# Moving half-finished one-hot words from ScalarE and VectorE to GpSimd in a recommender kernel, with five more filler matmuls

## The chip, the cores and the metric

The kernel runs on all 8 cores of one Trainium2 chip. Each core computes 128 of the 1,024 batch rows, and every core reads all the weights itself; the cores do not talk to each other. The metric is the device time in microseconds (us) of the slowest core.

## The reference

Each user has 200 history item numbers (0 means "no item") and 50 retrieved item numbers out of 12,500. The part that matters:

```python
mask = (sequence_ids != 0)[..., None]
gathered = item_embeddings[jnp.clip(sequence_ids - 1, 0)]
pooled = jnp.where(mask, gathered, 0.0).sum(axis=1) / jnp.maximum(mask.sum(axis=1), 1)
user_rep = pooled @ W_rec.T + b_rec
retrieved = item_embeddings[retrieved_indices].mean(axis=1)
gate = jax.nn.sigmoid(jnp.concatenate([user_rep, retrieved], axis=1) @ gate_W.T + gate_b)
fused = gate * user_rep + (1.0 - gate) * retrieved
logits = fused @ proj_W.T + proj_b
```

The embedding table is 12,500 x 512 in float32, the projection 512 x 12,500.

## The kernel before

**Gathering by counting.** No row is gathered. The kernel first counts, for each of its 128 batch rows, how often each item number occurs, and then multiplies these counts with the whole embedding table. A count table of one batch row is a 128 x 98 array: an item number is split into a low part (its row, 7 bits) and a high part (its column). TensorE makes it as a product of two one-hot arrays in 8-bit floats, so VectorE has to write, for every item number, a one-hot array of the low part (`lo_word`, 64 words of 16 bits) and one of the high part (`hi_word`, 49 words).

**Two steps for each one-hot.** VectorE first XORs a ramp with the item number (`compare_lo`, `compare_hi`), which leaves zero where they match. A second pass, of multiply and add, turns that into the wanted bytes: `lo_onehots` on VectorE for the low words, and `hi_onehots` for the high words, which exists twice, on ScalarE for the first ACT_GROUPS groups and on VectorE for the rest. The high words are finished in place.

**Groups.** The 128 batch rows are worked in eight groups of 24, 24, 24, 24, 16, 8, 4 and 4 rows (groups 0 to 7). The two one-hot arrays have four slots (ONEHOTS), so VectorE may compare group g only when the tables of group g - 4 are made. VectorE's order is written out: low compare of g, then `hi_onehots(g)` if it is VectorE's, high compare of g + 1, `lo_onehots(g)`. TensorE makes the tables of a group (`make_tables`, L624, two matmuls for a row) when both its arrays are finished; ScalarE copies them out of PSUM to `counts` (`take_table`, L320, up to eight rows at a time, three slots).

**Fillers.** TensorE's clock is kept up with matmuls whose results nobody reads (`keep_busy`, L657): WARM_UP of them before the first group, 4 after each of the groups 0, 1 and 2, and 5 after the last.

**Units.** Then come 49 units of two 128-row tiles of the embedding table. For each, ScalarE rounds the loaded rows to a high part (`split_high`, L343), VectorE subtracts it to get the low part (`split_low`, L523), and the counts become matmul weights: those of the history on VectorE (`hist_weight`, L517), those of the retrieved items on ScalarE (`retr_weight`, L335). TensorE adds both products (`sum_unit`, L638, eight matmuls of 512 columns). Four slots (PARTS) hold the parts and weights of as many units. Unit 0 is split early, in the middle of the table work (EARLY_SPLITS is 1); its weights are made when all tables are in `counts`. After the units there are the small dense layers and 50 units of the projection (L733 to L735). The loads of all of these stand on SP's queue, 16 units ahead.

## Time and profile before

| | us |
|---|---|
| device time, median of 3 runs | 207.86 (207.39 to 207.94) |
| device time of the profiled execution | 207.79 |
| span of its slowest core (core 2) | 206.0 |
| spans of its eight cores | 204.4 to 206.0 |
| TensorE busy in that span | 197.2 (96%) |
| VectorE / ScalarE / GpSimd busy | 161.9 / 156.7 / 1.4 |

The span is the time from a core's first to its last instruction. The device time is 1.79 us more than the longest span, for what lies around it. Busy shares are averages over stages with different limits; TensorE's contains the fillers.

### The profile page before, as it was taken

The numbers are of one execution on the slowest core, as the hardware profiler recorded it, in microseconds if no ns is written. First come the engines' busy times: TensorE is split into PE (matmuls) and PEld (weight loads), VectorE is DVE, ScalarE is ACT, GpSimd is POOL, SyncE is SP. The second block draws the span as 40 slices with busy tenths as digits, with TensorE's granted clock in tenths as the row PEclk, the third lists the DMA queues.
The fourth block names the chain that finished last, engine by engine and source line by source line (L and its number), as shares of the span: only waits on it lengthen the run. The fifth ranks groups of instructions, "written<-read, shape, count | busy, mean of one in ns | idle before, by whom it ended". The sixth has DMA issues, their size and how long they took to land.

```text
span 206.0 us, 3008 instructions; the slowest of 8 cores (204.4 to 206.0 us)
## 1 busy us (share of the span) xinstructions
PE 197.2 (96%) x1122; PEld 158.3 (77%) x1122; DVE 161.9 (79%) x219; ACT 156.7 (76%) x210; POOL 1.4 (1%) x9
## 2 busy tenths in 40 slices
PE   7698799999999999999999999999999999999994
PEld 3287676788888888888888889878878787878873
DVE  4999979897798877777877725778888898797970
ACT  2789999777777777777777636278989898898961
POOL 2000000000000000000000000000000000000000
PEclk9969999999999999999999999999999999999999
DMA  5999989999999999999999999999999999993223
GB/s 106 317 305 318 340 297 327 332 333 366 313 312 328 284 304 278 303 319 344 321 300 318 345 364 329 338 318 332 351 343 316 321 319 312 294 388 150 107 102 123
DMA packets 17607, 61.38 MB, mean 298 GB/s; under 512 B 2672, under 2 KB 3256, under 8 KB 17336
## 3 DMA queue, kind: packets, MB, share of 16 engines
q1 hardware_dynamic: 15106, 54.63, 83.3%
q10 hardware_dynamic: 2486, 6.55, 8.0%
q8 instruction: 9, 0.15, 0.3%
q14 instruction: 6, 0.05, 0.1%
HBM read 54.70 MB, written 6.47 MB: 297 GB/s over the span
## 4 chain that ended last, share of the span: by engine, by line
PE 83%; ACT 9%; DVE 4%; DMA 1%; issue 1%; DVEq 0%; ACTq 0%
PE psum L638 41%; PE psum L733 12%; PE psum L735 11%; PE psum L734 11%; ACT counts L320 5%; ACT hi_word L329 2%; PE psum L624 2%; PE psum L710 2%; PE psum L716 2%; PE psum L699 2%; ACT high L343 1%; DVE hi_word L484 1%; DMA raw_ids<-ids 1%; PE psum L652 1%; DVE lo_word L494 1%
## 5 line engine op out<-in xcount | busy, mean ns | idle before, releaser
L343 ACT ACTIVATE high<-raw 128x1024 fp32r<-128x1024 f32 x81 | 85.8, 1059 | 24.7 <-PE psum L638 19.2
L523 DVE TENSOR_TENSOR low<-raw,high 128x1024 fp32r<-128x1024 f32 x81 | 98.9, 1221 | 6.6 <-ACT high L343 5.9
L638 PE MATMUL psum<-high,weight 128*128 128x512 f32 x196 | 76.7, 392 | 0.6 <-DVE low L523 0.4
L638 PE MATMUL psum<-low,weight 128*128 128x512 f32 x196 | 76.4, 390 | 0.0
L638 PEld LDWEIGHTS psum<-high,weight 128*128 128x128 f32 x196 | 36.8, 188 | 8.9 <-DVE low L523 0.8
L638 PEld LDWEIGHTS psum<-low,weight 128*128 128x128 f32 x196 | 36.8, 188 | 7.5
L733 PE MATMUL psum<-high,weight 128*128 128x512 f32 (+1 forms) x100 | 39.5, 395 | 0.0
L735 PE MATMUL psum<-high,weight 128*128 128x512 f32 (+1 forms) x100 | 38.6, 386 | 0.0
L734 PE MATMUL psum<-low,weight 128*128 128x512 f32 (+1 forms) x100 | 38.5, 385 | 0.0
L517 DVE CAST weight<-counts 128x256 fp32r<-128x256 uint8 x49 | 14.3, 292 | 16.1 <-ACT high L343 15.1
L523 DVE TENSOR_TENSOR low<-raw_extra,high 128x1024 fp32r<-128x1024 f32 (+1 forms) x18 | 20.7, 1156 | 5.4 <-ACT high L343 5.0
L733 PEld LDWEIGHTS psum<-high,weight 128*128 128x128 f32 x100 | 18.8, 188 | 5.2 <-issue 1.1
L343 ACT ACTIVATE high<-raw_extra 128x1024 fp32r<-128x1024 f32 (+1 forms) x18 | 17.9, 1001 | 5.9 <-PE psum L735 4.7
L735 PEld LDWEIGHTS psum<-high,weight 128*128 128x128 f32 x100 | 18.8, 188 | 3.9
L734 PEld LDWEIGHTS psum<-low,weight 128*128 128x128 f32 x100 | 18.8, 188 | 3.6
L335 ACT ACTIVATE weight<-counts 128x256 fp32r<-128x256 uint8 x49 | 19.6, 399 | 0.0
L624 PE MATMUL psum<-hi_word,lo_word 125*128 125x98 fp8e5 x256 | 14.0, 219 | 4.1 <-DVE lo_word L510 2.1
L624 PEld LDWEIGHTS psum<-hi_word,lo_word 125*128 125x128 fp8e5 x256 | 13.4, 103 | 5.9 <-issue 3.0
L367 ACT ACTIVATE stage<-psum 128x512 f32<-128x512 f32 (+1 forms) x25 | 14.3, 571 | 2.3 <-PE psum L735 2.3
L657 PE MATMUL psum<-ones 128*128 128x512 bf16 x43 | 11.7, 425 | 1.2 <-POOL ones L300 1.2
L320 ACT ACTIVATE counts<-psum 128x784 uint16<-128x784 f32 (+1 forms) x17 | 12.0, 821 | 0.8 <-PE psum L624 0.8
L329 ACT ACTIVATE hi_word<-hi_word,word_shift,word_factor 128x2352 uint16<-128x2352 uint16 x4 | 9.4, 2348 | 1.0 <-DVE hi_word L484 1.0
(65 smaller groups left out, 78.4 us busy)
## 6 DMA issues: line engine op xcount, KB each, us to landing
raw<-emb SPq DMA_DIRECT2D x49, 512.0 KB, 17.2
raw<-w_proj SPq DMA_DIRECT2D x32, 512.0 KB, 19.0
raw_extra<-w_proj SPq DMA_DIRECT2D x16, 512.0 KB, 16.8
logits<-stage ACTq DMA_DIRECT2D x11, 512.0 KB, 8.1
wgate_sb<-w_gate SPq DMA_DIRECT2D x1, 2048.0 KB, 20.2
wrec_sb<-w_rec SPq DMA_DIRECT2D x1, 1024.0 KB, 19.4
logits<-stage ACTq DMA_DIRECT2D x2, 256.0 KB, 2.1
raw_extra<-w_proj SPq DMA_DIRECT2D x2, 212.0 KB, 21.6
```

The costliest lines, as they stand in the source:

```text
L320: nc.scalar.activation(counts[:, :, first:stop], table[:, i % TABLE_SLOTS, 0:stop - first, 0:HI].rearrange("p b h -> p h b"), ACT.Copy).th ...
L329: nc.scalar.activation(words, words, ACT.Relu, scale=word_factor[:, :], bias=word_shift[:, :])\
L335: nc.scalar.activation(weight[:, u % PARTS, :, 1, :], count_bytes[:, 2 * u:2 * u + 2, 1, :], ACT.Copy).then_inc(retr_weight_ready, 1)
L343: nc.scalar.activation(high[:, u % PARTS, 0:width(u)], raw_of(u)[:, 0:width(u)], ACT.Copy).then_inc(high_ready, 1)
L367: nc.scalar.activation(stage[:, s, half * NCOL:half * NCOL + block_cols(n)], logits[n % 8][:, 0:block_cols(n)], ACT.Copy).then_inc(block_t ...
L517: nc.vector.tensor_copy(weight[:, u % PARTS, :, 0, :], count_bytes[:, 2 * u:2 * u + 2, 0, :])\
L523: nc.vector.tensor_tensor(low[:, u % PARTS, 0:width(u)], raw_of(u)[:, 0:width(u)], high[:, u % PARTS, 0:width(u)].bitcast(F32), ALU.subtract)\
L624: last = nc.tensor.matmul(table[:, i % TABLE_SLOTS, j, 0:HI], lo_bytes[0:TILE_IDS, g % ONEHOTS, half * SIDE + r, :], hi_bytes[0:TILE_IDS, ...
L638: last = nc.tensor.matmul(to, weight[:, u % PARTS, t, which, :], part[:, u % PARTS, t * HID:(t + 1) * HID], start=tile == 0 and part is hi ...
L733: nc.tensor.matmul(to, mix_high[:, k, :], w_high, start=False, stop=False)
L734: nc.tensor.matmul(to, mix_high[:, k, :], w_low, start=False, stop=False)
L735: last = nc.tensor.matmul(to, mix_low[:, k, :], w_high, start=False, stop=k == KT - 1)
```

## The change

Five things are edited. The high words of groups 3 (24 rows, 2,352 words for each partition) and 4 (16 rows, 1,568 words) are finished by GpSimd, with the multiply-add that VectorE used; ScalarE finishes those of groups 0 to 2 and VectorE those of 5 to 7. TensorE waits on a semaphore of GpSimd's for the two groups. WARM_UP goes from 26 to 31. Both weights of unit 0 are made by VectorE. VectorE no longer waits for `high_ready` before the history weights of the first four units.

```diff
-ACT_GROUPS = 4
+ACT_GROUPS, POOL_GROUPS = 3, 2
...
-WARM_UP, BETWEEN, KEEP_BUSY = 26, {0: 4, 1: 4, 2: 4}, 5
+WARM_UP, BETWEEN, KEEP_BUSY = 31, {0: 4, 1: 4, 2: 4}, 5
...
+            for g in range(ACT_GROUPS, ACT_GROUPS + POOL_GROUPS):
+                pool.wait_ge(hi_compared, g + 1)
+                words = hi_word[:, g % ONEHOTS, 0:sets_of(g)]
+                nc.gpsimd.tensor_scalar(words, words, word_factor[:, :], word_shift[:, :], ALU.mult, ALU.add)\
+                    .then_inc(pool_hi_ready, 1)
...
             for u in range(E_UNITS):
                 if u >= EARLY_SPLITS:
                     split_high(u)
-                retr_weight(u)
+                    retr_weight(u)
...
-                dve.wait_ge(high_ready, u + 1)
+                if u >= PARTS:
+
+                    dve.wait_ge(high_ready, u + 1)
                 nc.vector.tensor_copy(weight[:, u % PARTS, :, 0, :], count_bytes[:, 2 * u:2 * u + 2, 0, :])\
                     .then_inc(hist_weight_ready, 1)
...
                 compare_lo(g)
-                if g >= ACT_GROUPS:
+                if g >= ACT_GROUPS + POOL_GROUPS:
                     hi_onehots(g)
...
                 hist_weight(u)
-                if u >= EARLY_SPLITS:
+                if u < EARLY_SPLITS:
+
+                    nc.vector.tensor_copy(weight[:, u % PARTS, :, 1, :], count_bytes[:, 2 * u:2 * u + 2, 1, :])\
+                        .then_inc(early_weight_ready, 1)
+                else:
                     split_low(u)
...
                 if g < ACT_GROUPS:
                     pe.wait_ge(hi_ready, g + 1)
+                elif g < ACT_GROUPS + POOL_GROUPS:
+                    pe.wait_ge(pool_hi_ready, g - ACT_GROUPS + 1)
                 else:
-                    pe.wait_ge(late_hi_ready, g - ACT_GROUPS + 1)
+                    pe.wait_ge(late_hi_ready, g - ACT_GROUPS - POOL_GROUPS + 1)
...
                 if which == 1:
-                    pe.wait_ge(retr_weight_ready, u + 1)
+                    if u < EARLY_SPLITS:
+                        pe.wait_ge(early_weight_ready, u + 1)
+                    else:
+                        pe.wait_ge(retr_weight_ready, u - EARLY_SPLITS + 1)
```

ScalarE's instructions from the high words of group 2 to the second unit, in the kernel before (L329 finishes high words, L320 takes tables, L335 makes weights, L343 splits):

```order
L329 ACTIVATE hi_word<-hi_word,word_shift,word_factor 128x2352 [waits hi_compared]
L320 ACTIVATE counts<-psum 128x98x8 [waits table_ready] x3
L329 ACTIVATE hi_word<-hi_word,word_shift,word_factor 128x2352 [waits hi_compared]
L320 ACTIVATE counts<-psum 128x98x8 [waits table_ready] x9
L320 ACTIVATE counts<-psum 128x98x4 [waits table_ready] x2
L335 ACTIVATE weight<-counts 128x2x128 [waits table_taken]
L343 ACTIVATE high<-raw 128x1024 [waits raw_loaded1]
```

and in the changed kernel (whose line numbers are 8 higher here):

```order
L337 ACTIVATE hi_word<-hi_word,word_shift,word_factor 128x2352 [waits hi_compared]
L328 ACTIVATE counts<-psum 128x98x8 [waits table_ready] x12
L328 ACTIVATE counts<-psum 128x98x4 [waits table_ready] x2
L351 ACTIVATE high<-raw 128x1024 [waits raw_loaded1,table_taken]
L343 ACTIVATE weight<-counts 128x2x128
```

The fourth finishing pass is gone from between the tables of groups 1 and 2, and the split of unit 1 follows the last table directly.

VectorE's instructions from the low compare of group 3 to the finished low words of group 4, in the kernel before (L494 and L484 are the compares, L503 and L510 finish words):

```order
L494 TENSOR_TENSOR lo_word<-lo_ramp,lo_runs 128x3072 [waits lo_spread]
L484 TENSOR_TENSOR hi_word<-hi_ramp,hi_id 128x1568 [waits table_ready]
L510 TENSOR_SCALAR lo_word<-lo_word 128x3072 [waits lo_compared]
L494 TENSOR_TENSOR lo_word<-lo_ramp,lo_runs 128x2048 [waits lo_spread]
L503 TENSOR_SCALAR hi_word<-hi_word,word_factor,word_shift 128x1568 [waits hi_compared]
L484 TENSOR_TENSOR hi_word<-hi_ramp,hi_id 128x784 [waits table_ready]
L510 TENSOR_SCALAR lo_word<-lo_word 128x2048 [waits lo_compared]
```

GpSimd's last instructions in the changed kernel, the first five of which it had before:

```order
L301 IOTA row_i 128x1
L302 MEMSET ones 128x128
L304 IOTA hi_ramp 128x196
L306 IOTA lo_ramp 128x64
L308 IOTA column 128x128
L313 TENSOR_SCALAR hi_word<-hi_word,word_factor,word_shift 128x2352 [waits hi_compared]
L313 TENSOR_SCALAR hi_word<-hi_word,word_factor,word_shift 128x1568 [waits hi_compared]
```

The pass over 1,568 words went from VectorE's queue to GpSimd's, and stands there behind the one over 2,352 words that was ScalarE's.

VectorE's instructions from the low part of unit 0 to that of unit 1, in the kernel before (L517 is the history weight):

```order
L523 TENSOR_TENSOR low<-raw,high 128x1024 [waits high_ready]
L517 CAST weight<-counts 128x2x128 [waits high_ready,table_taken]
L517 CAST weight<-counts 128x2x128 [waits high_ready]
L523 TENSOR_TENSOR low<-raw,high 128x1024 [waits high_ready]
L517 CAST weight<-counts 128x2x128 [waits high_ready]
```

and in the changed kernel (L574 is the weight for the retrieved items of unit 0):

```order
L532 TENSOR_TENSOR low<-raw,high 128x1024 [waits high_ready]
L526 CAST weight<-counts 128x2x128 [waits table_taken]
L574 CAST weight<-counts 128x2x128
L526 CAST weight<-counts 128x2x128
L532 TENSOR_TENSOR low<-raw,high 128x1024 [waits high_ready]
```

One weight conversion came in, and none of the three waits for ScalarE's split any more.

## Rows read from the trace of the kernel before

**Rows 1.** The head of the profile's page.
```profile
span 206.0 us, 3008 instructions; the slowest of 8 cores (204.4 to 206.0 us)
```

**Rows 2.** Spans and mean granted TensorE clock of three cores.
```profile
core 0: 204.8 us, clock 1.000
...
core 2: 206.0 us, clock 0.991
...
core 5: 204.9 us, clock 1.000
```

**Rows 3.** Waits on core 0 after 28 us: total, times, longest (us).
```profile
ACT high L343 <- PE psum L638: 20.4, 44, 1.0
```

**Rows 4.** Timeline of TensorE, core 2: start, length, instructions [idle before <- releaser].
```profile
1.16 7.28 PE L657 MATMUL psum<-ones 128*128 128x512 bf16 x26 [1.16 <-POOL ones L300]
10.58 3.77 PE L624 MATMUL psum<-hi_word,lo_word 125*128 125x98 fp8e5 x48 [2.14 <-DVE lo_word L510]
...
32.87 0.50 PE L638 MATMUL psum<-high,weight 128*128 128x512 f32 x1 [0.35 <-DVE low L523]
```

**Rows 5.** The same view, core 6, group 0.
```profile
10.69 3.85 PE L624 MATMUL psum<-hi_word,lo_word 125*128 125x98 fp8e5 x48 [2.44 <-DVE lo_word L510]
```

**Rows 6.** The same view, core 3, group 0.
```profile
10.17 2.40 PE L624 MATMUL psum<-hi_word,lo_word 125*128 125x98 fp8e5 x48 [1.66 <-DVE lo_word L510]
```

**Rows 7.** One stretch of core 2: window, length, TensorE busy (count), granted clock, DMA share, GB/s.
```profile
11.00:12.00 1.00, 1.00 (x17) 0.52 0.94 246
```

**Rows 8.** The same view as rows 4, core 0.
```profile
20.47 1.03 PE L657 MATMUL psum<-ones 128*128 128x512 bf16 x4
22.58 5.14 PE L624 MATMUL psum<-hi_word,lo_word 125*128 125x98 fp8e5 x104 [1.08 <-ACT counts L320]
28.01 0.55 PE L624 MATMUL psum<-hi_word,lo_word 125*128 125x98 fp8e5 x8 [0.29 <-DVE lo_word L510]
28.39 1.24 PE L657 MATMUL psum<-ones 128*128 128x512 bf16 x5
...
32.00 0.50 PE L638 MATMUL psum<-high,weight 128*128 128x512 f32 x1 [0.34 <-DVE low L523]
```

**Rows 9.** Timeline of ScalarE, core 0.
```profile
19.34 2.38 ACT L329 ACTIVATE hi_word<-hi_word,word_shift,word_factor 128x2352 uint16<-128x2352 uint16 x1
21.59 7.50 ACT L320 ACTIVATE counts<-psum 128x784 uint16<-128x784 f32 x11
29.12 0.42 ACT L335 ACTIVATE weight<-counts 128x256 fp32r<-128x256 uint8 x1
29.44 1.04 ACT L343 ACTIVATE high<-raw 128x1024 fp32r<-128x1024 f32 x1
```

**Rows 10.** Timeline of VectorE, core 0.
```profile
17.23 0.95 DVE L510 TENSOR_SCALAR lo_word<-lo_word 128x3072 uint16<-128x3072 uint16 x1
...
20.66 0.95 DVE L510 TENSOR_SCALAR lo_word<-lo_word 128x3072 uint16<-128x3072 uint16 x1
...
22.66 0.68 DVE L503 TENSOR_SCALAR hi_word<-hi_word,word_factor,word_shift 128x1568 uint16<-128x1568 uint16 x1
...
27.67 0.28 DVE L510 TENSOR_SCALAR lo_word<-lo_word 128x512 uint16<-128x512 uint16 x1
...
30.73 1.22 DVE L523 TENSOR_TENSOR low<-raw,high 128x1024 fp32r<-128x1024 f32 x1
```

**Rows 11.** Timeline of TensorE, core 7, group 0.
```profile
10.13 2.40 PE L624 MATMUL psum<-hi_word,lo_word 125*128 125x98 fp8e5 x48 [0.43 <-DVE lo_word L510]
```

**Rows 12.** Core 0: window, length, busy PE, PEld, DVE, ACT, POOL, clock, DMA share, GB/s.
```profile
10.00:20.00 10.00, 8.28 (x142) 6.82 (x143) 10.00 (x9) 10.00 (x10) 0.00 (x0) 1.00 0.98 323
```

**Rows 13.** Timeline of GpSimd, core 0: its last three instructions.
```profile
1.05 0.69 POOL L302 IOTA hi_ramp<- 128x196 uint16 x1
1.70 0.18 POOL L304 IOTA lo_ramp<- 128x64 uint16 x1
1.83 0.23 POOL L306 IOTA column<- 128x128 uint16 x1
```

More of the change, by code:

```diff
@@ L242, in build @@
         lo_compared = sem("lo_compared")
+        pool_hi_ready = sem("pool_hi_ready")
         late_hi_ready = sem("late_hi_ready")
@@ L254, in build @@
         retr_weight_ready = sem("retr_weight_ready")
+        early_weight_ready = sem("early_weight_ready")
         unit_used = sem("unit_used")
```

## The prediction

> **What bounds the kernel now.** I read the spans of the cores first. The page's head gives the slowest core 206.0 us [rows 1]; core 2 is that core, at a mean granted clock of 0.991, while cores 0 and 5 take 204.8 and 204.9 us at 1.000 [rows 2]. So about 1.1 us of the time belongs to something that only some cores have. The timeline of TensorE shows it: on core 2 the 26 warm-up fillers end at 1.16 + 7.28 = 8.44 us, TensorE stands for 2.14 us, and the 48 matmuls of group 0 then take 3.77 us [rows 4], at a granted clock of 0.52 [rows 7], the lower of the two levels. Core 6 stood 2.44 us and took 3.85 [rows 5]; core 3 stood 1.66 us and took only 2.40 [rows 6]. The 1.4 us that group 0 takes too long reappears later as 0.87 us: unit 1 starts at 32.87 on core 2 and at 32.00 on core 0 [rows 4, 8].
>
> Next, the end. From the start of unit 1 to the end core 0 takes 204.8 - 32.0 = 172.8 us and core 2 takes 206.0 - 32.87 = 173.1. In that stretch ScalarE's splits wait for TensorE to free a slot 44 times, 20.4 us in all [rows 3]. TensorE is the bound there, loads and the other engines run ahead, and nothing in the change touches it. Hence a microsecond won or lost before unit 1 is one in the time. The question is what sets the start of unit 1.
>
> Core 0 is the undisturbed case. Two queues arrive together. VectorE is busy 10.00 of 10 us, and so is ScalarE [rows 12]. VectorE finishes the low words of group 7 at 27.67 + 0.28 = 27.95; TensorE makes the tables at 28.01 to 28.56 [rows 8, 10]. ScalarE's 11 table copies run from 21.59 to 29.09, its weight of unit 0 starts at 29.12, the split of unit 1 at 29.44 [rows 9]. VectorE's low part of unit 1 runs from 30.73 to 31.95 [rows 10], and TensorE, which waited for it, starts at 32.00 [rows 8].
>
> **Fillers, 26 to 31.** A filler costs about 0.21 to 0.25 us (5 in 1.24, 4 in 1.03 [rows 8]), so five end some 1.1 us later: the wait of 2.14 us on core 2 becomes about 1.1, and that of 2.44 about 1.4, both less than the 1.66 us after which core 3's clock stood. On core 7, which waits only 0.43 us [rows 11], group 0 is late by 0.6 us; VectorE doesn't wait for it, and the pause before the next groups takes it up. I take the whole difference to the slowest undisturbed core: 206.0 - 204.9 = 1.1 us gained. Bounds: nothing, if the clock falls anyway, and 1.2 (down to core 0).
>
> **ScalarE loses a pass** of 21.59 - 19.34 = 2.25 us [rows 9]. It stood ahead of 11 copies that filled the time until 29.09, so ScalarE now has slack of about 2 us; what then sets the last copy is VectorE's 27.95. Alone this wins nothing on core 0.
>
> **VectorE loses a pass** of 1,568 words, listed at 0.68 us [rows 10]; the operations overlap by some 0.08, so 0.60. Group 7 is finished at 27.35, the last copy at 28.5.
>
> **Unit 0's weights and the dropped wait.** ScalarE's split of unit 1 starts with the last copy, at 28.5 rather than 29.44, and ends at 29.6. VectorE's three conversions are done by 29.2, and the low part follows the split: 29.6 + 1.2 = 30.8. TensorE: group 7's tables at 27.4 to 27.95, fillers to 29.0, then the eight matmuls of unit 0, which before lay between the fillers' end at 29.63 and the wait's start at 31.66 [rows 8], so at most 2.0 us: to 31.0 at the latest. I take 30.9 as unit 1's start, against 32.00. Both edits, with the 0.60 in them: 1.1 us.
>
> **GpSimd's two passes: the disputed price.** The trace has nothing like them. GpSimd's last instruction ends at 2.06 us, and its ramps read nothing. Its own time first. The ramps of 64 and 128 elements took 0.18 and 0.23 us [rows 13]: 0.8 ns for each further element and 0.13 fixed, which makes 3,920 words 3.4 us for both passes. That is a low bound, since nothing is read or multiplied. The ramp of 196 in runs of four took 0.69, or 3.5 ns each [rows 13]: 13.7 us, a high bound that I hold far, as the words lie in one run. ScalarE's pass, the same work, is 2.25 us for 2,352 words [rows 9], 0.96 ns each. I take 2.3 + 1.6 = 3.9 us.
>
> Whether that costs anything is the other half. If GpSimd works beside VectorE, the first pass has from about 17.3 us (the compare before the row at 17.23) to 21.6 (group 3's low words, the row at 20.66): 4.3 us for 2.3. The second has about 3.0 us for 1.6. Then the price is nothing. If the two take turns at the memory, each pass keeps VectorE standing for its length, and VectorE has no gap to give: 10.00 of 10.00 [rows 12]. Which of these? VectorE's finishing pass does 3,072 words in 0.86 us from start to start, 0.28 ns each, where ScalarE needs 0.96 [rows 9, 10]. An engine that goes over the same words 3.4 times as fast draws more than one ordinary path's worth of them, and its compares read two arrays at once; a fourth reader must take its share from somebody. Against it: ScalarE and TensorE read all this while, and no row shows VectorE standing for them. I take turns as likelier, at the full 3.9 us.
>
> The Trainium skill bears on this very point. Its page "SBUF — State Buffer", section "SBUF: two separate sides", says that GpSimd and VectorE share one pair of ports, that a VectorE operation with two SBUF inputs or in a two-port fast mode needs it, and that whoever starts first keeps it for the whole instruction while the other blocks. By that rule the sum is the one that I forecast; were it not to hold here, the rival below. No row of this trace has both at work, so it is neither confirmed nor refuted.
>
> **Sum**, against the profiled execution (206.0 span, 207.79 device, so 1.79 around it; the median of the runs, 207.86, is 0.07 higher): 206.0 - 1.1 (clock) - 1.1 (VectorE's pass, unit 0) + 3.9 (VectorE stands) = 207.7 span, 209.5 device. The low bound of the passes makes it 209.0, passes of 5.5 us 211.1. TensorE then waits about 21.5 to 23.9 us ahead of group 3, 2.4 us: the clock may fall again, as it did after 2.14 and 2.44, but group 3 in 3.8 rather than 2.4 us ends at 27.7, when VectorE (27.6) is ready for the next; it is hidden.
>
> **Rivals.**
> - *GpSimd works beside VectorE at no cost.* 206.0 - 1.1 - 1.1 = 203.8, device 205.6. This is the other side. For it: room of 4.3 and 3.0 us for passes of 2.3 and 1.6, and other engines that read undisturbed. Against it: VectorE's rate. It decides when VectorE's operations keep their lengths (0.95 us for 3,072 words [rows 10]) while GpSimd works. It stays a gain until VectorE loses 2.2 us in all.
> - *Partial sharing.* VectorE is slowed in part, say 1.2 to 2.9 us: 206.8 to 208.5, centre 207.5. Five parts of its chance lie in faster, six in the same.
> - *GpSimd gets no turn while VectorE is dense.* Its pass for group 3 starts only where VectorE itself stops: group 7's high compare needs group 3's tables, at about 26 us (four short operations before the row at 27.67, less 0.6). Then 2.3 us of pass, and the tables of groups 3 to 7 (22.58 to 28.56 before, 6.0 us) from 28.3 to 34.3 or, at the lower clock, 37: 6 to 9 us later than in the rival without cost: 212 to 215.
> - *The fillers do nothing for the clock.* It adds up to 1.1 us to any of these; with my forecast 210.6.
>
> **How the numbers follow.** Taking turns 46%, no cost 34%, partial 12%, no turn 8%; the clock's case is within each. The forecast is 209.5; its own range is 208.8 to 211. The range for 8 in 10 reaches to the rival without cost, and leaves out the third rival and little more: 205.3 to 211.0. About 0.3% (0.6 us) is what a measurement can tell from no change here: faster is below 207.24, 34 + 5 = 39%; the same 6%; slower 55%.
>
> **What the changed kernel's profile would show.** Right: VectorE has rows between 17 and 27 us that are longer than they were before by about GpSimd's passes, or idle time of that size; its last low words end near 31 us; unit 1 starts near 34.8; ScalarE waits for tables. Wrong: these rows keep their lengths, GpSimd's passes lie beside them, unit 1 starts near 30.9. GpSimd's rows should be near 2.3 and 1.6 us; far over 4.3 would make TensorE wait for GpSimd itself. In every case no core should show a clock of about 0.5 in group 0, and the stretch from unit 1 to the end should keep its 173 us.

## The result, and the profile after

The changed kernel takes 213.6 us (median of 4 runs) against 207.62 of the kernel before: 1.0286 times as long, 95% interval 1.0262 to 1.0311, or 6.0 us more. The forecast was 209.5, a loss of 1.7 us. One of the four runs (226.36 us) fell in a slower state in which one die's cores show a lower clock, and only the other three (213.22 to 213.82 us) count in the ratio.

The profiled execution took 213.82 us. The page's head and the slowest core (compare [rows 1, 2]):

```profile
span 212.0 us, 3018 instructions; the slowest of 8 cores (211.2 to 212.0 us)
```
```profile
core 2: 212.0 us, clock 0.981
```

All eight cores take 211.2 us or more, at mean clocks of 0.981 to 0.984, where before only two cores were below 0.999. GpSimd's timeline on core 2, one row for each pass:

```profile
17.38 10.35 POOL L313 TENSOR_SCALAR hi_word<-hi_word,word_factor,word_shift 128x2352 uint16<-128x2352 uint16 x1 [15.31 <-DVE hi_word L492]
...
27.72 1.65 POOL L313 TENSOR_SCALAR hi_word<-hi_word,word_factor,word_shift 128x1568 uint16<-128x1568 uint16 x1
```

The pass for group 3 has a length of 10.35 us, the smaller one behind it 1.65. VectorE on core 2 over that stretch (answers to [rows 10]):

```profile
5.27 1.38 DVE L492 TENSOR_TENSOR hi_word<-hi_ramp,hi_id 128x2352 uint16<-128x2352 uint16 x1
...
17.19 0.95 DVE L518 TENSOR_SCALAR lo_word<-lo_word 128x3072 uint16<-128x3072 uint16 x1
18.06 1.75 DVE L502 TENSOR_TENSOR lo_word<-lo_ramp,lo_runs 128x3072 uint16<-128x3072 uint16 x1
...
25.30 0.42 DVE L502 TENSOR_TENSOR lo_word<-lo_ramp,lo_runs 128x512 uint16<-128x512 uint16 x1
25.64 2.21 DVE L511 TENSOR_SCALAR hi_word<-hi_word,word_factor,word_shift 128x392 uint16<-128x392 uint16 x1
31.95 0.37 DVE L492 TENSOR_TENSOR hi_word<-hi_ramp,hi_id 128x392 uint16<-128x392 uint16 x1 [4.10 <-PE psum L639]
```

What matters is what is missing: from 17.38 to 25.6 us VectorE's operations last as long as they did before, within 0.01 us (0.95 for the pass of 3,072 words). They start 0.04 us earlier than on core 2 before, and from 22.6 us on some 0.6 us earlier, since the pass over group 4's high words is gone. Just one is stretched, a finishing pass over 392 words that takes 2.21 us instead of 0.37. GpSimd's pass ends at 27.73, inside that row. (VectorE has had no pause since the row at 5.27; nine operations are done and the tenth is under way when GpSimd is called. This count matters further down.) Then VectorE stands 4.10 us, since the compare of group 7 needs group 3's tables. TensorE on core 2 (answers to [rows 4, 8]):

```profile
10.54 2.39 PE L639 MATMUL psum<-hi_word,lo_word 125*128 125x98 fp8e5 x48
...
20.44 1.03 PE L675 MATMUL psum<-ones 128*128 128x512 bf16 x4
27.84 7.84 PE L639 MATMUL psum<-hi_word,lo_word 125*128 125x98 fp8e5 x112 [6.37 <-issue]
```

Group 0 runs at full clock now, 2.39 us. But after the fillers of group 2, which end at 21.47, TensorE stands for 6.37 us, and the 112 matmuls of groups 3 to 7 take 7.84 us. The window from 28 to 34 us on core 2 shows why (length, busy PE, PEld, DVE, ACT, POOL, clock, DMA share, GB/s; compare [rows 7]):

```profile
28.00:34.00 6.00, 6.00 (x81) 6.00 (x80) 2.05 (x6) 3.21 (x4) 1.36 (x1) 0.54 1.03 300
```

The granted clock, 0.54 of full speed on average, is near its lower level after TensorE stood. Units 0 and 1 on core 0 start here (the rows between are the eight matmuls of unit 0):

```profile
36.79 0.47 PE L656 MATMUL psum<-high,weight 128*128 128x512 f32 x1 [0.23 <-DVE weight L526]
...
38.72 0.50 PE L656 MATMUL psum<-high,weight 128*128 128x512 f32 x1
```

Unit 1 starts at 38.72 rather than 32.00 [rows 8]; from there to the end it is 173.2 us, against 172.8 before. Nearly the whole loss lies ahead of unit 1. GpSimd's pass is far over the 4.3 us that the prediction named as the point from which TensorE would wait for GpSimd itself.

### The profile page after: what moved, and what is told of

It reads as the page before. It is cut to its first block, busy times and chain, and to the rows that moved or that the text cites. A ratio compares the mean times of both kernels' runs of the same rounds, so it can differ in the third digit from the quotient of the medians.

```text
span 212.0 us, 3018 instructions; the slowest of 8 cores (211.2 to 212.0 us)
## 1 busy us (share of the span) xinstructions
PE 200.1 (94%) x1127; PEld 159.8 (75%) x1127; DVE 163.4 (77%) x219; ACT 154.5 (73%) x208; POOL 13.4 (6%) x11
## 4 chain that ended last, share of the span: by engine, by line
PE 83%; DVE 11%; issue 2%; ACT 2%; DMA 1%; DVEq 0%; ACTq 0%
PE psum L656 41%; PE psum L751 11%; PE psum L753 11%; PE psum L752 11%; DVE lo_word L502 4%; DVE hi_word L492 3%; PE psum L639 3%; DVE lo_word L518 2%; PE psum L734 2%; PE psum L728 2%; PE psum L717 2%; DMA raw_ids<-ids 1%; PE psum L670 1%; ACT counts L328 1%; ACT high L351 1%
## 5 line engine op out<-in xcount | busy, mean ns | idle before, releaser
L639 PE MATMUL psum<-hi_word,lo_word 125*128 125x98 fp8e5 x256 | 15.0, 227 | 7.6 <-issue 6.4
L639 PEld LDWEIGHTS psum<-hi_word,lo_word 125*128 125x128 fp8e5 x256 | 14.4, 109 | 9.5 <-issue 6.8
L343 ACT ACTIVATE weight<-counts 128x256 fp32r<-128x256 uint8 x48 | 19.1, 399 | 0.0
L675 PE MATMUL psum<-ones 128*128 128x512 bf16 x48 | 13.7, 440 | 1.2 <-POOL ones L302 1.2
L313 POOL TENSOR_SCALAR hi_word<-hi_word,word_factor,word_shift 128x2352 uint16<-128x2352 uint16 (+1 forms) x2 | 12.0, 5999 | 15.3 <-DVE hi_word L492 15.3
```

Of the source, the lines that this page charges most:

```text
L343: nc.scalar.activation(weight[:, u % PARTS, :, 1, :], count_bytes[:, 2 * u:2 * u + 2, 1, :], ACT.Copy).then_inc(retr_weight_ready, 1)
L639: last = nc.tensor.matmul(table[:, i % TABLE_SLOTS, j, 0:HI], lo_bytes[0:TILE_IDS, g % ONEHOTS, half * SIDE + r, :], hi_bytes[0:TILE_IDS, ...
L675: nc.tensor.matmul(hist_sum.rearrange("p (a b) -> p a b", b=P), ones[:, :], ones[:, :].unsqueeze(1).broadcast_to([P, HID // P, P]), start= ...
```

## The experiments

All but one start from the changed kernel, and a diff is against it unless the text says otherwise. Ratios are to the kernel before, on the same chip. Several chips were used, and the median of the kernel before lay between 207.6 and 208.0 us on those with a ratio, so a difference between the times of two runs is good to a few tenths of a us.

**Is it the first use?** The Trainium skill's page "GPSIMD Engine Reference", section "2.1 Instruction dispatch", says that the first call of freshly loaded GpSimd code costs about 6 us more, with no instruction of its own in the profile. A pass of 10.35 us followed by one of 1.65 looks like that.

```diff
+            pool.wait_ge(ramps_ready, 5)
+            nc.gpsimd.tensor_scalar(pool_scratch[:, :], column[:, 0:16], 1.0, 0.0, ALU.mult, ALU.add)
```

> The changed kernel, with one tiny multiply-add of 16 elements on GpSimd right after its ramps, at about 2 us, so that the passes over the high words are no longer its first of this operation. Theory A (first use): the first multiply-add on GpSimd costs some 8 us once, whatever VectorE does; then this kernel shows a pass of 2.0 to 2.4 us at 17.4 us instead of 10.35, and the time falls from 213.6 to about 205.6 if VectorE is not slowed and to about 209.5 if it stands for the passes. Theory B (no turn): GpSimd waited for a gap in VectorE's dense stream; the pass still takes 10.35 us and the time stays at 213.6. Theory C (GpSimd is slow while VectorE works, bit by bit): as B.

GpSimd's first multiply-add and its pass of group 3 on core 5, the slowest:

```profile
2.17 0.20 POOL L312 TENSOR_SCALAR pool_scratch<-column 128x16 uint16<-128x16 uint16 x1
...
17.97 10.36 POOL L317 TENSOR_SCALAR hi_word<-hi_word,word_factor,word_shift 128x2352 uint16<-128x2352 uint16 x1 [15.60 <-DVE hi_word L496]
```

214.09 us, ratio 1.030 (1.0261 to 1.0339). The small multiply-add takes 0.20 us, and the later pass still takes 10.36 (core 5). Theory A falls. The 6 us that the Trainium skill states for freshly loaded code appear in neither row.

**The change without GpSimd, and the fillers alone.**

```diff
-ACT_GROUPS, POOL_GROUPS = 3, 2
+ACT_GROUPS, POOL_GROUPS = 4, 0
```

> The changed kernel with the high words of groups 0 to 3 back on ScalarE and those of group 4 back on VectorE; 31 fillers, both weights of unit 0 on VectorE and the dropped wait stay. By the prediction's terms 1.1 us for the clock and 0.5 for the weights, without the 0.6 of VectorE's pass: about 206.1. If the clock term is noise, 207.1. If this is far over 207, the loss of the change is not GpSimd's, which all three theories exclude.

207.52 us, ratio 0.9978 (0.9959 to 0.9997).

The fillers alone, against the kernel before:

```diff
-WARM_UP, BETWEEN, KEEP_BUSY = 26, {0: 4, 1: 4, 2: 4}, 5
+WARM_UP, BETWEEN, KEEP_BUSY = 31, {0: 4, 1: 4, 2: 4}, 5
```

> The kernel before with 31 fillers instead of 26 and nothing else. If five more fillers keep the clock up in group 0 on every core: no core at a mean clock under 0.998, about 206.7. If the clock falls for another reason: 207.6 as before.

207.6 us, ratio 0.9993 (0.9971 to 1.0016). In its profile no core ran group 0 at the lower clock, yet the slowest span is 205.5. That is core 0, on which the item numbers landed late: VectorE's first operation on them starts there at 3.81 us, against 3.17 on core 7 of the same execution.

So the slowest core is only partly the one whose clock fell. The fillers are worth 0.1 us by the ratio and 0.6 at most, not 1.1; fillers and the edits to unit 0 together 0.5 (0.1 to 0.9). GpSimd's two passes cost the rest, about 6 us.

**A bench of the passes.** GpSimd's pass over 2,352 words is put ahead of the table stage, alone and beside streams of nine VectorE operations (`hi_word` slot 3 for GpSimd, `lo_word` for VectorE):

```diff
+            for phase in range(5):
+                pool.wait_ge(dve_go, phase + 1)
+                words = test[:, 0:1] if phase == 0 else test
+                nc.gpsimd.tensor_scalar(words, words, 1.0, 0.0, ALU.mult, ALU.add).then_inc(pool_done, 1)
...
+                    if phase == 2 or phase == 4 and i % 3 < 2:
+                        nc.vector.tensor_tensor(out, src, src, ALU.bitwise_xor).then_inc(bench_step, 1)
+                    else:
+                        nc.vector.tensor_scalar(out, src, 1.0, 0.0, ALU.mult, ALU.add).then_inc(bench_step, 1)
```

> The changed kernel with five measurements put ahead of it, each a multiply-add on GpSimd in place over 2,352 words of 16 bits (64 words in the first): (0) the first use, VectorE idle; (1) VectorE idle; (2) beside nine XORs of two arrays on VectorE; (3) beside nine multiply-adds of VectorE, 3,072 words each; (4) beside XOR, XOR, multiply-add in turn. Its time is not compared, its table stage runs after all five. Theory A: (0) takes some 8 us, (1) about 2 to 2.4, and (2) to (4) no more than twice that; the pass of the table stage is short too. Theory B: (0) is short, (1) about 2.2, (2) to (4) last as long as VectorE's nine operations, 8 to 15 us, whose lengths stay. Theory C: (2) to (4) some 10 us, with no VectorE operation stretched. Taking turns: (2) to (4) about 2.2 us plus the operation in flight, and one VectorE operation is 2.2 us longer.

GpSimd's five rows (the first covers 196 words), and VectorE's second to ninth XOR (its first starts at 7.88) and second to ninth multiply-add:

```profile
5.12 0.35 POOL L319 TENSOR_SCALAR hi_word<-hi_word 128x196 uint16<-128x196 uint16 x1 [3.04 <-DVE mark L569]
5.68 2.15 POOL L319 TENSOR_SCALAR hi_word<-hi_word 128x2352 uint16<-128x2352 uint16 x1 [0.21 <-DVE mark L572]
8.04 3.60 POOL L319 TENSOR_SCALAR hi_word<-hi_word 128x2352 uint16<-128x2352 uint16 x1 [0.21 <-DVE mark L572]
25.03 2.78 POOL L319 TENSOR_SCALAR hi_word<-hi_word 128x2352 uint16<-128x2352 uint16 x1 [13.39 <-DVE mark L572]
34.81 3.58 POOL L319 TENSOR_SCALAR hi_word<-hi_word 128x2352 uint16<-128x2352 uint16 x1 [6.99 <-DVE mark L572]
```
```profile
9.55 15.38 DVE L578 TENSOR_TENSOR lo_word<-lo_word 128x3072 uint16<-128x3072 uint16 x8
...
25.72 8.98 DVE L580 TENSOR_SCALAR lo_word<-lo_word 128x3072 uint16<-128x3072 uint16 x8
```

Alone the pass takes 2.15 us. Beside XORs it takes 3.60: it waits for the XOR in flight to end at 9.63 and then runs 2.0. Eight XORs take 15.38 us where eight of 1.67 make 13.4, so one of them is 1.95 us longer; the multiply-adds lose the same. This is turn-taking, at the full length of the pass, as the prediction had it. The Trainium skill's page "SBUF — State Buffer", section "SBUF: two separate sides", says that whichever of the two engines starts first keeps the shared pair of ports for the whole instruction; this bench agrees (1.95 us lost for a pass that runs 2.0). Yet in the table stage of this same kernel GpSimd's two passes take 12.28 us together, as in the changed kernel (11.98). There the measurement differs from the rule as the prediction read it: in the changed kernel GpSimd was ready at 17.38 us, and VectorE's next operation, at 18.06, went ahead of it all the same. Something there denies the turn.

**Operand kinds.** The second bench repeats this with columns for GpSimd's factor and shift, as in the kernel, and with VectorE's operations in the kernel's forms and order:

```diff
+POOL_SCALARS = ["columns", "columns", "columns", "numbers", "numbers", "numbers", "numbers", "columns"]
+STREAMS = ["", "xxxxxxxxx", "tttttttttttt", "lllllllll", "hhhhhhhhhhh", "ppppppppp", "lhflhflhf", "lhflhflhf"]
```

(x is a plain XOR, t a plain multiply-add, l and h the compares, f the finishing pass, p a multiply-add with columns.)

> The changed kernel with eight measurements put ahead of its table stage, each a multiply-add on GpSimd in place over 2,352 words: (1) VectorE idle; (2) beside nine XORs of two plain arrays; (3) beside twelve multiply-adds of VectorE with constants; (4) beside nine XORs in the low compare's form (repeated operands); (5) beside eleven in the high compare's form; (6) beside nine multiply-adds of VectorE whose factor and shift are columns in SBUF; (7) and (8) beside the kernel's own order, low compare, high compare, finishing pass, three times. In (1) to (3) and (8) GpSimd takes its factor and shift from columns in SBUF, as in the kernel; in (4) to (7) they are constants. In the first bench GpSimd had constants and got its turn after one VectorE operation. Theory D (columns): what kept GpSimd out for 8 us is its own column operands; then (2), (3), (8) last as long as VectorE's stream, 8 to 13 us, and (4) to (7) under 4 us. Theory E (VectorE's forms): it is the repeated operands of the compares; then (4), (5), (7), (8) are long and (2), (3), (6) short. If all are short, it is something else about the table stage. Alone, (1) should take 2.15 us.

GpSimd's rows for (1), (2), (3) and (8):

```profile
9.23 2.31 POOL L320 TENSOR_SCALAR hi_word<-hi_word,word_factor,word_shift 128x2352 uint16<-128x2352 uint16 x1 [7.16 <-DVE mark L583]
11.76 6.92 POOL L320 TENSOR_SCALAR hi_word<-hi_word,word_factor,word_shift 128x2352 uint16<-128x2352 uint16 x1 [0.22 <-DVE mark L583]
28.92 4.55 POOL L320 TENSOR_SCALAR hi_word<-hi_word,word_factor,word_shift 128x2352 uint16<-128x2352 uint16 x1 [10.24 <-DVE mark L583]
...
98.06 5.77 POOL L320 TENSOR_SCALAR hi_word<-hi_word,word_factor,word_shift 128x2352 uint16<-128x2352 uint16 x1 [10.06 <-DVE mark L583]
```

With constants, (4) to (7) take 2.77 to 3.63 us. Columns cost two more turns: 6.92 - 3.60 is 3.3, two XORs of 1.67; 4.55 - 2.78 is 1.8, two multiply-adds of 0.87. One turn each for the two columns and one for the words fits. But the pass goes through in 5.8 us in the kernel's own order, not 10.35, so D holds in part, and E falls.

**Forcing the turn.**

```diff
                 lo_onehots(g)
+                if ACT_GROUPS <= g + 1 < ACT_GROUPS + POOL_GROUPS:
+                    dve.wait_ge(pool_hi_ready, g + 2 - ACT_GROUPS)
```

> The changed kernel in which VectorE, after finishing the low words of groups 2 and 3, waits until GpSimd has finished the high words of groups 3 and 4. All theories of the wait for a turn agree that GpSimd's passes then take about 2.2 and 1.6 us, the first from the end of VectorE's operation at 18.1 us. VectorE stands for some 2.1 and 1.6 us; with the 0.6 that it saves, its chain is 3.2 us longer than without GpSimd; measured against 207.5 of the kernel without GpSimd: about 210.2 us, 3 us below the changed kernel. If the passes stay long even with VectorE idle (10 us), GpSimd is slow by itself here, and the time is well over 213.

GpSimd's two passes on core 4, and VectorE's first operation behind each wait:

```profile
17.52 2.94 POOL L313 TENSOR_SCALAR hi_word<-hi_word,word_factor,word_shift 128x2352 uint16<-128x2352 uint16 x1 [15.44 <-DVE hi_word L492]
...
23.24 2.29 POOL L313 TENSOR_SCALAR hi_word<-hi_word,word_factor,word_shift 128x1568 uint16<-128x1568 uint16 x1 [2.78 <-DVE hi_word L492]
```
```profile
20.50 1.76 DVE L502 TENSOR_TENSOR lo_word<-lo_ramp,lo_runs 128x3072 uint16<-128x3072 uint16 x1 [2.21 <-POOL hi_word L313]
...
25.57 1.23 DVE L502 TENSOR_TENSOR lo_word<-lo_ramp,lo_runs 128x2048 uint16<-128x2048 uint16 x1 [1.56 <-POOL hi_word L313]
```

210.73 us, ratio 1.0121 (1.0046 to 1.0197): with VectorE standing 2.21 and 1.56 us the kernel is 2.9 us faster than the changed one. The pass needs no 10 us; it needs VectorE out of the way.

The cores of this run differ. On all of them TensorE stood 2.46 us ahead of group 3. Group 3's tables and the start of unit 1, on core 5 and then on core 4:

```profile
23.68 2.39 PE L641 MATMUL psum<-hi_word,lo_word 125*128 125x98 fp8e5 x48 [2.46 <-DVE lo_word L518]
...
34.55 0.50 PE L658 MATMUL psum<-high,weight 128*128 128x512 f32 x1
```
```profile
24.07 3.03 PE L641 MATMUL psum<-hi_word,lo_word 125*128 125x98 fp8e5 x48 [2.46 <-DVE lo_word L518]
...
36.07 0.49 PE L658 MATMUL psum<-high,weight 128*128 128x512 f32 x1
```

Core 5 kept its clock (mean 1.000, span 207.4 us). On core 4 it fell (mean 0.984, span 208.8). Cores 3 and 6 look like core 5, with unit 1 at 34.76 and 34.61 us; cores 1 and 2 like core 4, at 35.81 and 35.57.

**What the lower clock costs.**

```diff
-WARM_UP, BETWEEN, KEEP_BUSY = 31, {0: 4, 1: 4, 2: 4}, 5
+WARM_UP, BETWEEN, KEEP_BUSY = 31, {0: 4, 1: 4, 2: 33}, 5
```

> The changed kernel with 33 fillers instead of 4 after group 2, so that TensorE works while it waits for GpSimd. The 112 table matmuls of groups 3 to 7 took 7.84 us there and 5.5 before. If the lower clock is what that costs: no low clock, about 1.5 to 2 us less, 211.6 to 212.1. If the tables are bound by ScalarE's copies and VectorE's last compare and not by the clock: 213.6 as before.

TensorE on core 7, the fillers after group 2 and the tables of groups 3 to 7:

```profile
20.64 7.29 PE L675 MATMUL psum<-ones 128*128 128x512 bf16 x33
28.04 5.40 PE L639 MATMUL psum<-hi_word,lo_word 125*128 125x98 fp8e5 x112
```

211.81 us, ratio 1.0171 (1.0108 to 1.0234). The same 112 matmuls take 5.40 us, and the time falls by about 2 us. The other 4 of the 6 us are what is left for the passes and the wait.

**Only the smaller pass.**

```diff
-ACT_GROUPS, POOL_GROUPS = 3, 2
+ACT_GROUPS, POOL_GROUPS = 4, 1
```

> The changed kernel with ScalarE finishing groups 0 to 3 and GpSimd only group 4 (1,568 words). If GpSimd gets no turn before VectorE's short operations at about 25.6 us: its pass begins at 20.7 and lasts until about 27.3, TensorE's tables of groups 4 to 7 follow it to about 30.5, and the time is 2 to 2.5 us over that without GpSimd (207.5): 209.7. If the wait is always some 8.3 us: pass until 30.6, time about 213. If it gets its turn after one operation: pass 1.7 to 2.6 us, about 208.5.

GpSimd's pass on core 3, and the stretched VectorE operation:

```profile
20.50 6.27 POOL L313 TENSOR_SCALAR hi_word<-hi_word,word_factor,word_shift 128x1568 uint16<-128x1568 uint16 x1 [18.42 <-DVE hi_word L492]
```
```profile
25.33 1.55 DVE L511 TENSOR_SCALAR hi_word<-hi_word,word_factor,word_shift 128x392 uint16<-128x392 uint16 x1
```

210.08 us, ratio 1.0087 (1.0059 to 1.0115). The pass was called 3.1 us later than group 3's in the changed kernel and got through beside the same VectorE operation, the finishing pass of group 6. It waits for a place in VectorE's queue, not for a time.

**Constants in the kernel.** This kernel leaves out the separate weight of the retrieved items in groups 3 and 4.

```diff
-                nc.gpsimd.tensor_scalar(words, words, word_factor[:, :], word_shift[:, :], ALU.mult, ALU.add)\
+                nc.gpsimd.tensor_scalar(words, words, -255 / 256 / P * (FP8_ONE << 8), float(FP8_ONE << 8), ALU.mult, ALU.add)\
```

> The changed kernel with constants for GpSimd's factor and shift instead of the two columns in SBUF. That gives the retrieved items of groups 3 and 4 the weight of history items, so this kernel leaves out their separate weight; the work is the same. In the benches a pass with constants ran after one VectorE operation, one with columns after three. Theory D (each column operand needs a turn of its own): the pass of group 3 lasts from 17.4 to about 20.2 (0.8 of waiting and 2.0), VectorE's next operation is 1.95 us longer, group 4's pass costs it 1.3; 2.65 us over the kernel without GpSimd (207.5), about 210.2. If it is not the columns: 10.35 us and 213.6 again.

GpSimd's pass of group 3 on core 7, and the two stretched VectorE operations:

```profile
18.07 9.03 POOL L313 TENSOR_SCALAR hi_word<-hi_word 128x2352 uint16<-128x2352 uint16 x1 [15.99 <-DVE hi_word L492]
```
```profile
25.01 2.31 DVE L511 TENSOR_SCALAR hi_word<-hi_word,word_factor,word_shift 128x784 uint16<-128x784 uint16 x1
27.24 1.65 DVE L492 TENSOR_TENSOR hi_word<-hi_ramp,hi_id 128x392 uint16<-128x392 uint16 x1
```

212.89 us, ratio 1.0226 (1.0183 to 1.027). Missed: the pass still takes 9.03 us. It goes through beside VectorE's previous column operation, the finishing pass of group 5 (2.31 us instead of 0.47), and group 4's pass follows beside the next compare. In the table stage every pass that had to wait so far got in beside a multiply-add of VectorE that takes columns, and none between compares and plain finishing passes.

**Waits as in the bench.** Ahead of VectorE's compares, waits that are long fulfilled:

```diff
                 if g + 1 < GROUPS:
+                    dve.wait_ge(hi_compared, g + 1)
                     compare_hi(g + 1)
```

> The changed kernel, columns as there, in which each high compare on VectorE also waits for the high compare before it, a wait that is fulfilled by then. In the bench with the kernel's order, columns and waits of this kind, the pass took 5.8 us; in the table stage it takes 10.35. Theory F (how far VectorE's instructions are released ahead decides whether a gap opens): the pass falls from 10.35 towards 5.3, and the stretched VectorE operation comes at about 20.7 us instead of 25.6. If the waits don't matter: 10.35 us.

```diff
+                if g > 1:
+                    dve.wait_ge(hi_compared, g + 1)
                 compare_lo(g)
...
+                    if g > 1:
+                        dve.wait_ge(lo_ready, g)
                     compare_hi(g + 1)
```

> As e10, with a wait for the operation before the last ahead of every low and high compare from group 2 on. Theory F: GpSimd gets its turns after three VectorE operations: pass of group 3 from 17.4 to 22.7, that of group 4 behind it to about 25; VectorE's chain is 2.0 + 1.3 - 0.6 = 2.7 us longer than without GpSimd, and TensorE starts group 3 at 22.7, hardly later than before; about 210.5 us. If the waits don't matter: 213.6.

213.89 us (one run) and 213.83, ratio 1.0276 (1.0226 to 1.0326), with passes of 10.35 us in both. Theory F falls.

**The moment of the call.** In all benches GpSimd was called as VectorE's stream began. Now it is called after n of its operations (GO_AT):

```diff
+STREAMS = ['lhflhflhflhf', 'lhflhflhflhf', 'lhflhflhflhf', 'lhflhflphflphf', 'xxxxxxxxx', 'tttttttttttt', 'lhflhflhflhf', 'lhflhflhflhf']
+GO_AT = [0, 2, 5, 2, 4, 4, 8, 2]
...
+                    pool.wait_ge(bench_step, 2 + sum(len(x) for x in STREAMS[:phase]) + GO_AT[phase])
```

> The changed kernel with eight measurements ahead of its table stage, as in the second bench, but with GpSimd called in the middle of VectorE's stream rather than at its start. The stream is low compare, high compare, finishing pass, four times, without a pause; GpSimd's multiply-add over 2,352 words with constants is called (1) at the start, (2) after two operations, (3) after five, (7) after eight; (4) after two, in a stream that has multiply-adds with column operands at places 8 and 12; (5) after four of nine plain XORs; (6) after four of twelve plain multiply-adds; (8) as (2), with columns for GpSimd. Theory H (a dense stream that is already running is not interrupted, one that starts together with the call is): (1) gets its turn after one operation, about 3.6 us; (2), (3), (7), (8) wait until the stream ends, up to 15 us, (4) until the first column operation, and (5), (6) to the end of theirs. If the call's moment does not matter: (2), (3), (7) take 2.9 to 3.6 us, (8) about 6, and what keeps GpSimd out in the table stage is not in the order, the forms or the density of VectorE's operations.

Measurements (3) and (7), called after five and after eight operations:

```profile
51.25 2.80 POOL L324 TENSOR_SCALAR hi_word<-hi_word 128x2352 uint16<-128x2352 uint16 x1 [18.49 <-DVE hi_word L615]
...
121.30 6.63 POOL L324 TENSOR_SCALAR hi_word<-hi_word 128x2352 uint16<-128x2352 uint16 x1 [16.91 <-DVE hi_word L615]
```

All the others were served in 2.8 to 3.6 us (with columns 5.7); (7) alone ran only when the stream had ended, with no VectorE operation stretched. This is the table stage's picture in a bench. H was right that there is a closed state, wrong that two operations make it.

A short pause ends it. The last operation beside (2) and the first beside (3):

```profile
43.25 0.95 DVE L618 TENSOR_SCALAR lo_word<-lo_word 128x3072 uint16<-128x3072 uint16 x1
44.28 1.76 DVE L608 TENSOR_TENSOR lo_word<-lo_ramp,lo_runs 128x3072 uint16<-128x3072 uint16 x1
```

VectorE only waits there for its own last operation, and stands 0.08 us. GpSimd's last turn, in (2), was nine operations before this pause, and yet the call of (3), after five more, was served. Read with the next bench: what is counted begins anew at a pause, not at GpSimd's last turn.

**Counting it out.**

```diff
+STREAMS = ['lhf' * 5] * 4 + ['x' * 20] * 3 + ['t' * 20] * 3 + ['lhflhflhflhfphflhf']
+GO_AT = [5, 6, 8, 11, 6, 8, 14, 6, 8, 14, 10]
```

> The changed kernel with eleven measurements ahead of its table stage: GpSimd's multiply-add with constants over 2,352 words, called after n operations of a dense VectorE stream. The kernel's order, fifteen operations: n = 5, 6, 8, 11 (measurements 1 to 4). Twenty plain XORs (1.67 us each): n = 6, 8, 14 (5 to 7). Twenty plain multiply-adds (0.87 us each): n = 6, 8, 14 (8 to 10). The kernel's order with one column multiply-add at place 13, n = 10 (11). A served call takes 2.8 to 3.7 us. If it is the number of operations since the last pause that closes the stream: n = 5 and 6 served in all three kinds, n = 8 and more wait for the stream's end (up to 12, 21 and 12 us). If it is the time since then: the XORs are closed at n = 6 already (10 us) and the multiply-adds still open at n = 8 (7 us). If it is the kind of operation that follows the call, XORs and multiply-adds are served at every n. Measurement 11: served before or behind the column operation if such an operation opens the stream, else at the end.

Measurements (1), (2), (5), (8) and (11): the kernel's order after five operations and after six, XORs after six, multiply-adds after six, and the stream with one column operation:

```profile
17.22 2.79 POOL L324 TENSOR_SCALAR hi_word<-hi_word 128x2352 uint16<-128x2352 uint16 x1 [15.14 <-DVE hi_word L615]
39.37 13.42 POOL L324 TENSOR_SCALAR hi_word<-hi_word 128x2352 uint16<-128x2352 uint16 x1 [19.36 <-DVE lo_word L618]
...
105.59 25.29 POOL L324 TENSOR_SCALAR hi_word<-hi_word 128x2352 uint16<-128x2352 uint16 x1 [10.22 <-DVE lo_word L598]
...
207.32 14.09 POOL L324 TENSOR_SCALAR hi_word<-hi_word 128x2352 uint16<-128x2352 uint16 x1 [5.42 <-DVE lo_word L600]
...
273.80 4.09 POOL L324 TENSOR_SCALAR hi_word<-hi_word 128x2352 uint16<-128x2352 uint16 x1 [13.37 <-DVE lo_word L608]
```
```profile
17.91 3.70 DVE L608 TENSOR_TENSOR lo_word<-lo_ramp,lo_runs 128x3072 uint16<-128x3072 uint16 x1
...
49.82 0.95 DVE L618 TENSOR_SCALAR lo_word<-lo_word 128x3072 uint16<-128x3072 uint16 x1
```

After five operations the call is served at the next boundary (the compare at 17.91 takes 3.70 us instead of 1.75). After six it is not: GpSimd's pass runs to 52.79, 2.0 us past the stream's end at 50.77, while all nine VectorE operations keep their lengths. Six XORs are 10 us, six multiply-adds 5: both are closed, and they waited 23.3 and 12.1 us for the end of their streams. Every later call, of each kind, waited for the end too; the expectation had six still served. It isn't the time: the multiply-adds were closed 5.4 us after their start, the kernel's order still open at 7.0. Nor is it the kind, since all three close. The number of operations since VectorE's last pause fits every measurement; the last open call is after five in the kernel's order, and after four for XORs and multiply-adds, where five wasn't tried. It fits the table stage too, where GpSimd was called after nine. In (11), called after ten, GpSimd got in beside the column operation.

**Small operations between the large ones, in the kernel.**

```diff
+            def small_op(g):
+                if 2 <= g <= 4:
+                    nc.vector.tensor_scalar(tiny[:, small[0], :], is_retr[:, :], word_factor[:, :], word_shift[:, :], ALU.mult, ALU.add)
...
+                small_op(g)
                 lo_onehots(g)
```

> The changed kernel with seven tiny multiply-adds of one element on VectorE between its operations of groups 2 to 4, with factor and shift from columns in SBUF. If a column operation opens the boundary: GpSimd gets its turn as in the bench, after one to three large operations; the pass of group 3 takes 3 to 6 us instead of 10.35, VectorE operations between 18 and 23 us are stretched by 1.95 and 1.3, and the time is near that of the forced turn plus seven small operations of about 0.07 us, 210.5 to 211.5. If not: 10.35 us, and 214.

> As e14, with constants instead of columns in VectorE's tiny operations. If it is the columns that open the boundary, the pass stays at about 10.4 us and the time at 214; if any small operation does, as in e14.

GpSimd's pass of group 3 with columns and with constants in the small operations, and the stretched finishing pass of the latter:

```profile
17.64 4.81 POOL L314 TENSOR_SCALAR hi_word<-hi_word,word_factor,word_shift 128x2352 uint16<-128x2352 uint16 x1 [15.56 <-DVE hi_word L500]
```
```profile
17.77 5.51 POOL L314 TENSOR_SCALAR hi_word<-hi_word,word_factor,word_shift 128x2352 uint16<-128x2352 uint16 x1 [15.70 <-DVE hi_word L500]
```
```profile
21.25 2.84 DVE L526 TENSOR_SCALAR lo_word<-lo_word 128x3072 uint16<-128x3072 uint16 x1
```

210.92 us, ratio 1.0155 (1.0122 to 1.0188), with columns; 209.42 us (one run) with constants. Seven added operations on VectorE, which had no time to spare, take 2.7 and 4.2 us off the changed kernel. It is not the columns as such: multiply-adds of one element with constants, 0.14 us each, let GpSimd in as well. The operation that is stretched is the large one right behind a small one, with columns behind the second small one after the call (20.35 us), with constants behind the third (21.19).

## Why the prediction was wrong

- **What bounds the kernel** held. From unit 1 to the end it is 173 us in every profile here, and what happens ahead of unit 1 is the time.
- **The clock term** was mis-sized. The fillers did what was forecast (group 0 at 2.4 us on all cores), but as a whole they are worth 0.1 us (0.6 at most), not 1.1. I took the slowest core's loss for the time's: when its clock holds, a core on which the item numbers landed late is the slowest.
- **ScalarE's and VectorE's passes and unit 0's weights.** In every profile with these edits unit 1 starts about 1.93 us after unit 0, where it was 2.44: the 0.5 us forecast for the weights is there. The 0.6 of VectorE's pass could only be won with GpSimd at no cost.
- **GpSimd's own time** held: 3.9 us forecast for both passes; measured 2.31 with VectorE idle for the larger (in the bench) and 1.65 for the smaller (in the changed kernel, mostly with VectorE standing).
- **The step that failed: "I take turns as likelier", the 3.9 us for which VectorE stands.** The engines do exclude each other, as the first bench shows, and the forecast let GpSimd have its turn as soon as it asked. In the table stage it asked after nine operations without a pause; in the bench it wasn't let in when it asked after six or more. In place of 3.9 us on VectorE's queue there came 8.3 us of waiting for GpSimd, 6.4 us in which TensorE stood, 4.1 in which VectorE waited for tables, and the lower clock for groups 3 to 7. Where the turn is forced, VectorE stands 3.77 us, and on the cores that kept their clock unit 1 starts at 34.55 to 34.76 us, forecast 34.8: this part of the sum comes out. The time is 210.7, not 209.5.
- **A lower clock that is "hidden"** missed as well, which only the forced turn shows. TensorE stood 2.46 us ahead of group 3, as forecast (2.4), but where the clock fell it was not always hidden: on core 4 the tables of groups 4 to 7 take 5.03 us, unit 1 starts at 36.07, 1.3 us after the forecast, and this is the slowest core. With the clock term that was mis-sized, it stands behind the 1.2 us between 210.7 and 209.5; how much of it is whose, no run separates.
- **The rival "GpSimd gets no turn while VectorE is dense"** is what happened, at 8%: 212 to 215 forecast, 213.6 measured. Its detail was a little off: the pass got in not where VectorE stopped (26 us) but beside the last column operation before that (25.7), and it had the lower clock right. The trace before bore on it, as VectorE had no pause from 5.3 to 28 us; that such a stream closes to GpSimd, where a fresh one doesn't, no row of it could show.
- **The rivals without cost and with partial sharing** are excluded by the benches: each pass of GpSimd's costs a working VectorE its own length (1.95 us for one that runs 2.0).

The loss of some 6 us against the kernel without GpSimd divides, by the runs, into 3 for what the passes cost when the turn is forced (210.7 against 207.5, with the clock's fall on some cores in it), and 3 for the denied turn. Some 2 of the changed kernel's loss are the lower clock's, since fillers alone win them back; they overlap with these two parts. Why the sixth operation closes the stream, and why a small or a column operation opens it, no run here shows. The count of operations fits every measurement of the benches; that it is what closes the table stage's stream is inferred. That the two columns take a turn each is inferred from the lengths of the passes; it wasn't seen directly. The kernel without GpSimd is the only version whose interval lies below 1: 0.9978 (0.9959 to 0.9997).

## What to carry to other kernels

Work that was moved to GpSimd beside a VectorE without pauses was paid twice here: VectorE loses the pass's length, and GpSimd may first wait for many VectorE operations. Count its latency up to VectorE's next pause, not its own duration. If it must be done, give it its turn by a wait of VectorE's (210.7 us here) or by small operations (209.4 in one run). A pause of 0.1 us sufficed between the streams of the bench; that wasn't tried in the table stage. When a term of the sum is the slowest core's excess over the others, look at what makes the next core slow before booking it.

## What the runs showed of the hardware

- GpSimd's multiply-add over 2,352 words of 16 bits takes 2.15 us alone, 2.31 with column operands, and 2.0 once it has its turn; its first use showed no extra time (0.35 us for 196 words).
- It and a VectorE operation exclude each other, for XORs of two arrays (XOR 1.95 us longer) and for multiply-adds (eight take 8.98 us where 7.0 were due) alike.
- GpSimd got its turn in a stream of VectorE operations when called after up to five of them since a pause (up to four for XORs alone and multiply-adds alone), and not when called after six or more, be they 0.87 or 1.67 us long. A pause of 0.08 us starts the count anew. A multiply-add of VectorE with column operands (2.72 us instead of 0.88), or one of a single element (0.14 us) between the large ones, let it in again; waits that were already fulfilled did not (10.35 us).
- TensorE's clock was near 0.5 of full for a stretch after TensorE had stood 2.14, 2.44 and 6.37 us, and full after 1.66. After 2.46 us in the kernel with the forced turn it fell on some cores (0.50 on core 4) and stayed at 1.00 on others (core 5).
